# Cross-attention and feed-forward kernel: the loop over steps 2 to 11 written out

### Which function is being tuned?

```python
def reference(x, ctx, Wq, bq, Wk, bk, sign, scale):   # x (32, 56, 512), ctx (32, 1500, 512), float32
    xn = layernorm(x)                                 # over the last axis, eps 1e-5
    Q = einsum('btx,dx->btd', xn, Wq) + bq
    K = einsum('bpx,dx->bpd', ctx, Wk) + bk
    attn = softmax(einsum('btd,bpd->btp', Q, K) / sqrt(512))
    x = x + einsum('btp,bpd->btd', attn, ctx)
    return x + einsum('bsi,io->bso', layernorm(x), sign) * softplus(scale)
```

### What does the change do?

The helper that drives every engine's stream through the 16 steps calls the body for each step from a Python loop. The stream of each engine then holds 16 bodies instead of 8 and no branch, and semaphore targets, DMA addresses and step numbers are constants throughout. The bodies themselves, their order and their waits stay as they are.

```diff
         def over_steps(engine, step):
-            step(0, 0, 0)
-            step(1, 1, 0)
-            with engine.Fori(0, STEPS // 2 - 3) as i:
-                step(i * 2 + 2, 0, i + 1)
-                step(i * 2 + 3, 1, i + 1)
-            for p in range(STEPS - 4, STEPS):
+            for p in range(STEPS):
                 step(p, p % 2, p // 2)
```

### What does the profiler show before the change?

How to read it: one execution, slowest core, us unless ns; L and a number is a source line. 1 busy time by engine, 2 the same in 40 slices (tenths; PEclk the granted TensorE clock), 3 DMA queues, 4 the chain that set the end, 5 groups by cost and what they waited for, 6 DMA issues and landing times.

```text
span 497.4 us, 14632 instructions
## 1 busy us (share of the span) xinstructions
PE 490.0 (99%) x5884; PEld 281.8 (57%) x5884; DVE 391.9 (79%) x667; ACT 311.9 (63%) x826; POOL 30.6 (6%) x92
## 2 busy tenths in 40 slices
PE   9999999999999999999999999999999999999997
PEld 6655453755747365564736556473645647374544
DVE  2998988897878889787878969787896987868623
ACT  3386569486666848666684866668585666756420
POOL 2000010100000010100001010000101000000000
PEclk9999999999999999999999999999999999999999
DMA  8996856829384672928467391937639193780000
GB/s 284 417 386 258 323 224 227 337 63 426 115 332 194 230 331 96 426 76 345 179 253 308 121 422 55 374 151 277 284 142 415 46 404 126 280 262 20 21 18 18
DMA packets 22310, 115.26 MB, mean 232 GB/s; under 512 B 3481, under 2 KB 3705, under 8 KB 9993
## 3 DMA queue, kind: packets, MB, share of 16 engines
q1 hardware_dynamic: 21846, 114.81, 59.2%
q10 hardware_dynamic: 432, 0.00, 0.0%
HBM read 111.13 MB, written 3.67 MB: 231 GB/s over the span
## 4 chain that ended last, share of the span: by engine, by line
PE 89%; DVE 2%; ACT 1%; issue 0%
PE attended L795 34%; PE scores L816 31%; PE bank_c L760 11%; PE scores L780 3%; PE bank_a L826 3%; PE bank_a L827 3%; PE bank_a L830 3%; PE bank_b L780 1%; DVE turned L476 1%; ACT probs L399 0%; DVE gmax L550 0%; DVE turned L492 0%; DVE x L570 0%; PE bank_a L887 0%; DVE ystat L575 0%; PE bank_a L750 0%
## 5 line engine op out<-in xcount | busy, mean ns | idle before, releaser
L476 DVE STREAM_TRANSPOSE turned<-keys 128x768 f32<-128x768 f32 x240 | 215.8, 947 | 4.5 <-DMA keys<-in_ctx 2.1
L816 PE MATMUL scores<-turned,qT 32*56 32x384 f32 (+1 forms) x4096 | 170.9, 478 | 1.3 <-DVE turned L476 1.1
L795 PE MATMUL attended<-keys,probsT 125*56 125x512 f32 x768 | 168.2, 594 | 0.0
L816 PEld LDWEIGHTS scores<-turned,qT 32*56 32x56 f32 x4096 | 98.4, 124 | 75.5 <-issue 37.9
L358 ACT ACTIVATE probs<-probs 32x128 f32<-32x128 f32 (+1 forms) x240 | 72.1, 301 | 69.4 <-DVE probs L590 63.9
L795 PEld LDWEIGHTS attended<-keys,probsT 125*56 125x56 f32 x768 | 51.1, 130 | 104.8 <-issue 103.0
L358 ACT ACTIVATE qT<-qT 32x448 f32<-32x448 f32 (+2 forms) x182 | 95.6, 525 | 6.2 <-DVE qT L525 1.8
L358 ACT ACTIVATE xnT<-xn_turned 32x128 f32<-32x128 f32 (+1 forms) x224 | 65.8, 294 | 8.8 <-DVE xn_turned L515 3.4
L399 ACT ACTIVATE probs<-scores,ebias 120x512 f32<-120x512 f32 x48 | 32.4, 684 | 48.3 <-DVE ebias L557 48.3
L760 PEld LDWEIGHTS bank_c<-xnT,wqk 128*128 128x128 f32 x480 | 54.7, 192 | 9.3 <-issue 8.4
L760 PE MATMUL bank_c<-xnT,wqk 128*128 128x112 f32 x480 | 57.4, 278 | 0.6 <-ACT xnT L358 0.6
(11 more groups left out here) (112 smaller groups left out, 311.0 us busy)
## 6 DMA issues: line engine op xcount, KB each, us to landing
keys<-in_ctx SPq DMA_DIRECT2D x95, 1024.0 KB, 8.1
x_norm<-in_x SPq DMA_DIRECT2D x32, 112.0 KB
x_res<-in_x SPq DMA_DIRECT2D x32, 112.0 KB
out<-x1n SPq DMA_DIRECT2D x30, 112.0 KB
keys<-in_L_xattn_Wk SPq DMA_DIRECT2D x2, 512.0 KB, 5.5
keys<-in_L_xattn_Wq SPq DMA_DIRECT2D x2, 512.0 KB, 6.7
keys<-in_ctx SPq DMA_DIRECT2D x1, 896.0 KB
probsT<-in_L_ffn_sign SPq DMA_DIRECT2D x2, 256.0 KB, 20.4
```

What stands on the lines that cost most here:

```text
L476: nc.vector.transpose(turned[:, j, :, :, :].rearrange("p b k c -> p (b k) c"), keys[par][:, :, :, QUAD * j:QUAD * (j + 1)].rearrange("p b ...
L795: mm = pe.matmul(attended[b * HALF:b * HALF + T, :], probsT[0:Q, k, b * HALF:b * HALF + T], keys[par][0:Q, b, k, :], start=(k == 0), stop= ...
L816: mm = pe.matmul(columns[b * HALF:b * HALF + T, :, 0:n], qT[rows, (j - i) % QUADS, j // QUADS, b, :], turned[rows, j, b, :, 0:n], start=(j ...
```

### What were the times without the change?

| | |
|---|---|
| median of 3 runs | 499.43 us |
| the profiled execution: its own time, its span | 499.33 us, 497.4 us |
| TensorE matmul busy, weight loads busy | 490.0 us (99%), 281.8 us |
| VectorE busy, ScalarE busy, GpSimd busy | 391.9 us (79%), 311.9 us (63%), 30.6 us (6%) |
| TensorE's share of the chain of waits that ended last | 89% |
| moved by DMA | 115.26 MB, 232 GB/s on average |
| of that, instructions: queues q8 and q14 | 0.38 MB and 0.07 MB |

### Faster or slower?

The kernel needs nearly the same time, 0.35% more.

| | before | after |
|---|---|---|
| median, 5 runs each beside one another | 499.43 us (498.94 to 501.70) | 501.48 us (501.18 to 502.00) |
| ratio, 95% interval | | 1.0035 (1.0020 to 1.0049) |
| profiled execution: time, span | 499.33 us, 497.4 us | 501.18 us, 499.0 us |

The kernel became slower by 0.35%, 1.0 to 2.4 us by the interval. The five lines that went move every line number down: the scores are L811, the weights' first product is L841.

The account below looks back on a forecast made before the run. TensorE, its matmuls busy for 99% of the span, was taken to set the end. 499.43 us, minus 0 for branch and register work, plus 0.7 for first-time code, gave 500.1 us, range 498.8 to 501.8 us.

Parts of the forecast that it names:

- The stops in the steps: TensorE's scores in eight more first-time steps: late instruction fetches add 1.4 us at most, 0.7 us likelier.
- The loop has nothing to give back on TensorE: TensorE, steps 4 to 11 against written-out step 12: both 28.79 us a step, so removing branch and register work gains 0 us.
- the strongest case against its own sum: Step 2's 0.43 us is loop entry, step 13's 0.24 us chance, fetches never stall: 499.0 us; chance of faster 0.08.
- First-time code stops TensorE: TensorE's scores: late fetches cost 0.17 us per first-time step on average, 1.4 us at most for eight, 0.7 us likelier.
- the loop's entry: Step 2, first half of the loop's first pass: its 0.43 us may belong to entering the loop, which goes away.
- what is added is code that is met for the first time: Instruction queue q8: some 0.4 MB more code, no load by itself, but a late fetch would stop TensorE; plus 0.7 us.

### Why the range held, and what the sum left out

The main cause of the loss, as far as the traces show it, is the longer TensorE stream, with which the first scores start 1.0 us later (28.82 us against 27.80 on average), and the longer SyncE stream, with which the end comes 0.33 us later. The stops in the steps, the only loss that the prediction had counted, nearly cancel on average. So the range held in part by luck: the steps brought less than the 0.7 us forecast for them, and two losses that the sum did not have brought more.

**The start, which the sum did not have.** In the five traces whose TensorE stream is written out, or as long by instructions that only run at the end, the data came at 178 to 267 GB/s between 4 and 7 us, and the first scores started at 28.48 to 29.22 us (28.82 on average). In the five whose TensorE stream is short it came at 303 to 355 GB/s, and they started at 27.60 to 28.08 us (27.80). Within each of the three sets of experiments that ran together, the long streams started 0.76 us or more behind the short ones. Step 1 waits for keys and takes some of it back: at the scores of step 2 the averages are 87.33 and 86.57 us, so 0.76 us are left, and TensorE, 98% busy, never makes them good. That the stream's length does it is shown, by one trace of a kernel that kept every loop and only had 0.37 MB more of TensorE's instructions behind its end (28.69 us), beside one trace with as much behind VectorE's (27.62 us). How it slows the loads is not shown; q8, the queue that brings TensorE's instructions, has no packet in any of the ten traces between the start of the span and 24.9 us.

**The end, which the sum did not have either.** With SyncE written out it took 2.33 to 2.35 us from the last store's issue to the end of the span in three traces; with SyncE's loop 2.00 to 2.01 us in four traces and 3.26 us in one. Putting SyncE's loop back into the changed kernel took the 0.33 us away. They lie behind the landing of the last store. What SyncE's longer stream does there is not shown; in the three traces with it the other instruction queue, q14, has an 8 KB packet 0.3 us behind the end of the span, and in the five with the loop it has none there.

**"The loop has nothing to give back on TensorE": right for steps 4 to 11, wrong for step 2.** In all six traces with TensorE's loop steps 4 to 11 ran at 28.77 to 28.79 us each, while step 2, the first half of the loop's first pass, took 29.03 to 30.02 us (29.51 on average). Written out, step 2 took 28.79 to 28.86 us in four traces. So the 0.43 us that step 2 lost in the prediction's trace came with the loop's first pass and went with it, which the prediction had set down as the strongest case against its own sum, and the change gives back 0.7 us there on average. But it was a late fetch too, as the prediction first took it: in the four of these six traces where the loads of step 2 stop for 0.25 us or more, they go on 1.4 to 1.6 us after a 16 KB packet on q8 landed. With the packet 3.5 to 3.7 us behind the start of the step's scores the step lost 0.24 to 0.43 us, with 4.4 to 4.6 us 0.96 to 1.23. Written out, with the packet at 3.4 to 3.7 us, it lost 0 to 0.07 us; by that an estimated 0.2 us or more are the loop's own and the rest goes by the packet.

**"First-time code stops TensorE": right in kind, too large as a net term.** Eight more first-time steps were put at 1.4 us at most and 0.7 us with the loop's entry taken off. Steps 4 to 11 took 230.42 to 231.29 us written out (231.00 on average of four) against 230.32 with the loop, 0.7 us more; in the first pair of traces it was 0.88. Each longer stop follows a 16 KB packet of instructions on q8, and its length goes by how late the packet comes: in step 4 of the four traces written out the packet started 5.28, 5.29, 5.72 and 6.32 us behind the start of the scores, and the step lost 0, 0, 0.50 and 0.90 us. With 0.7 us back in step 2, the stretch from step 2 to step 15 comes out nearly even: 375.46 us on average written out, 375.33 us with the loop. That evenness hangs on which traces are taken: three of the kernel before and two of the changed one, without the variants, give 374.86 and 375.38 us, 0.5 us more.

**The sum.** 0.7 us were forecast for the stops, net of the loop's entry, and nothing else. The averages of the traces give 0.76 (start) + 0.1 (steps) + 0.33 (end) = 1.2 us; those of the two kernels alone give 1.0 + 0.5 + 0.3 = 1.8 us, without the one late end of the kernel before. Measured were 1.0 to 2.4 us (ratio 1.0020 to 1.0049 of 499.43 us), and when the changed kernel was run again 0.4 to 1.9 us (1.0008 to 1.0039). The range of 498.8 to 501.8 us held 501.48 us, near its upper end. The step that fell short is that "what is added is code that is met for the first time" was followed into the steps alone, where the rows showed it, and not to the two ends.

The times of the kernels with one part written out do not confirm this division. With TensorE alone written out the kernel took 0.05% less to 0.24% more than before, with the other four engines alone 0.03 to 0.31% more. By the traces the first should lose about 0.9 us and the second 0.33; the middles are 0.45 and 0.85 us. The intervals allow the division, but what else the other engines' longer streams cost, if anything, is open.

The Trainium skill, in "Runtime: NRT & Kernel Launch", section "Instruction fetch mechanics", says that code comes in blocks of 16 KiB into 128 KiB on TensorE; the trace agrees with the block, with 46 packets for 0.75 MB. The section also gives branches as a reason to prefer full unrolling; by the measurement the loop was the faster form here, and its body was not fetched again: between 132 and 379 us q8 has no packet before, and 23 after.

### What carries over to other kernels?

When the engine that sets the end runs looped and written-out steps at the same rate, there is little to win by writing it out; here the loop's first pass alone had a cost. Look at the two ends of the kernel too: a TensorE stream longer by 0.37 MB delayed the first scores by a microsecond here, before any of what was added ran. And trace a kernel more than once before a few tenths of a microsecond are given a cause: the stop in step 4 of written-out code ranged from 0 to 0.9 us between runs, that in the loop's first pass from 0.2 to 1.2 us.

### What was not expected of the hardware?

- A longer TensorE stream slowed the first loads of data: 355, 341 and 345 GB/s from 4 to 7 us in three traces of the kernel before, 197 and 178 GB/s in two of the changed one.
- A loop body of two steps was fetched in its first pass and stayed with TensorE for the other four. It is about 92 KB: the eight further steps brought 0.37 MB more, 46 KB a step.
- The stop at a 16 KB block of code costs 0 to 0.9 us in the scores, and nothing that shows in the products of 512 columns around them. The longer stops all end 1.3 to 1.6 us after the block has landed, so what counts is when it comes.
